# First attention: scores by row halves in 256-column blocks, projection by column halves, its bias as a row of ones

## The edit

Scores: the 12 heads become three groups of four, each a matmul of 64 rows and 256 columns: heads 0 to 3 in partitions 0 to 63, heads 4 to 7 and 8 to 11 in partitions 64 to 127. Each key block now holds two heads, one in each row half (head h and h + 4), so that `kbd` has 8 blocks instead of 12, and GpSimd fills 4 of them with a mask of two heads. The first group writes the second half of bank 0, the others bank 1. Projection: the part with 64 outputs runs as two matmuls of 256 columns in the two column halves. Its bias is row 64 of the weights' second part, against a row of ones in `oT`; VectorE then only adds. `KB` is 8, `HK` is 4.

```diff
+HK = DT // DH
+KB = 2 * HK
-        kbd = work(2 * IPT * NH * WIN, b=2, i=IPT, h=NH)
+        kbd = work(2 * IPT * KB * WIN, b=2, i=IPT, h=KB)
...
             sp.wait_ge(late_in, 64)
+            sp.wait_ge(gp_zero, 3)
+            for k in range(2):
+                col = _B["proj"].start + k
+                sp.dma_start(wproj[DT:DT + 1, 1, halves(k)], d["bcols"][0:KROWS[k], col:col + 1].rearrange("p o -> o p"),
+                             allow_slow_non_contiguous=True)\
+                    .then_inc(late_in, 16)
...
 def win_scores(i, b, p):
                 pe.wait_ge(w_sub.sem, w_sub.done(pair - 1))
-                for part in range(2):
+                pe.sem_inc(met_pe, 1)
+                for rows, part, at in ((slice(0, DT), 0, 0), (slice(DT, P), 0, 0), (slice(DT, P), 1, HK)):
+                    bank, lo = (0, HK * WIN) if rows.start == 0 else (1, at * WIN)
                     for r in range(2):
                         img = 2 * p + r
                         q = slice(WIN * img, WIN * img + WIN)
-                        o = slice(WIN * r, WIN * r + WIN)
-                        rr, h0, h1 = ((slice(0, P), 0, HM), (slice(DT, P), HM, NH))[part]
-                        mm = pe.matmul(PS[o, part, 0:(h1 - h0) * WIN].rearrange("p (h n) -> p h n", n=WIN),
-                                       qT[rr, b, part, q], kbd[rr, b, img, h0:h1, :], start=True, stop=True)
+                        o = PS[WIN * r:WIN * r + WIN, bank, lo:lo + HK * WIN].rearrange("p (h n) -> p h n", n=WIN)
+                        mm = pe.matmul(o, qT[rows, b, part, q], kbd[rows, b, img, at:at + HK, :], start=True, stop=True)
...
 def win_proj(i, b, u, ending=False):
                 for k in range(2):
-                    mm = pe.matmul(PS[0:KROWS[u], item.bank, :], w[k], oT[:, k, :], start=k == 0, stop=k == 1)
+                    if u == 0:
+                        mm = pe.matmul(PS[:, item.bank, :], w[k], oT[:, k, :], start=k == 0, stop=k == 1)
+                        continue
+                    for r in range(2):
+                        mm = pe.matmul(PS[DT * r:DT * r + DT, item.bank, 0:TT // 2], w[k],
+                                       oT[:, k, TT // 2 * r:TT // 2 * r + TT // 2], start=k == 0, stop=k == 1)
...
-            pe.wait_ge(w_zero, 4)
+            pe.wait_ge(w_zero, 5)
+            pe.wait_ge(late_in, 96)
...
 def win_shift(pair, p):
-                s = heads(PS[:, 0:2, :].rearrange("p b n -> p (b n)")[:, 0:NH * WIN])
+                s = heads(PS[:, 0:2, :].rearrange("p b n -> p (b n)")[:, HK * WIN:HK * WIN + NH * WIN])
...
 def win_drain_proj(i, b, k, ending=False):
-                x = XT[rr, k, bass.ds((2 * i + b) * TT, TT)]
-                dve.scalar_tensor_tensor(out=x, in0=PS[rr, item.bank, :], scalar=bc("proj", k, KROWS[k]), in1=x,
-                                         op0=ALU.add, op1=ALU.add).then_inc(item.drain.sem, 1)
+                parts = 1 + k
+                n = TT // parts
+                for r in range(parts):
+                    x = XT[0:KROWS[k], k, bass.ds((2 * i + b) * TT + n * r, n)]
+                    ins = dve.tensor_tensor(x, PS[KROWS[k] * r:KROWS[k] * r + KROWS[k], item.bank, 0:n], x, ALU.add)
+                ins.then_inc(item.drain.sem, 1)
...
 def win_spread(i, b):
-                for h in range(HM):
+                for h in range(HK):
                     ins = pool.tensor_scalar(kbd[:, b, :, h, :], kraw.rearrange("p (i n) -> p i n", i=IPT),
-                                             kmask[:, h:h + 1], None, ALU.mult)
+                                             kmask_half[:, h:h + 1], None, ALU.mult)
...
             pool.wait_ge(w_zero, 4)
+            pool.memset(oT[DT:DT + 1, 1, :], 1.0).then_inc(w_zero, 1)
+            pool.wait_ge(w_zero, 5)
             win_spread(0, 0)
```

More of the change, by code:

```diff
@@ L360, in build @@
         qbias = work(1)
-        kbias = work(HM)
+        kmask_half = work(HK)
         kbias2 = work(NH - HM)
@@ L1274, in win_tails @@
                     else:
-                        mine = DT // DH + op - 1
-                        ins = act.activation(kbd[DT:P, b, :, HM + op - 1, :],
+                        mine = HK + op - 1
+                        ins = act.activation(kbd[DT:P, b, :, HK + op - 1, :],
                                              PS[DT:P, item.bank, :].rearrange("p (i n) -> p i n", i=IPT), ACT.Identity,
@@ L1535, in _ @@
             dve.tensor_scalar(qbias, qk[:, 0:1], float(DH) ** -0.5, None, ALU.mult).then_inc(consts_ready, 1)
-            dve.tensor_tensor(kbias, kmask, qk[:, 1:2].broadcast_to([P, HM]), ALU.mult).then_inc(consts_ready, 1)
-            dve.tensor_tensor(kbias2, kmask[:, DT // DH:HM], qk[:, 2:3].broadcast_to([P, NH - HM]), ALU.mult)\
+            dve.tensor_tensor(kmask_half, kmask[:, 0:HK], kmask[:, HK:HM], ALU.add).then_inc(consts_ready, 1)
+            dve.tensor_tensor(kbias2, kmask[:, HK:HM], qk[:, 2:3].broadcast_to([P, NH - HM]), ALU.mult)\
                 .then_inc(consts_ready, 1)
@@ L1677, in win_drain_proj @@
             def win_drain_proj(i, b, k, ending=False):
-                rr, item = slice(0, KROWS[k]), win_item_proj(i, b, k, ending)
+                item = win_item_proj(i, b, k, ending)
                 dve.wait_ge(*item.filled())
-                x = XT[rr, k, bass.ds((2 * i + b) * TT, TT)]
-                dve.scalar_tensor_tensor(out=x, in0=PS[rr, item.bank, :], scalar=bc("proj", k, KROWS[k]), in1=x,
-                                         op0=ALU.add, op1=ALU.add).then_inc(item.drain.sem, 1)
+                parts = 1 + k
[4 more added lines that the diff above has]
+                ins.then_inc(item.drain.sem, 1)
             def win_tile_dve(i, b, first=False, more=True):
```

## What the kernel has to compute

```python
def sparse_attn(y):                       # y: (64 images, 64 tokens, 192)
    qkv = (y @ qkv_w + qkv_b).reshape(B, nW, WIN, 3, NH, dh)
    q, k, v = (qkv[:, :, :, 0], qkv[:, :, :, 1], qkv[:, :, :, 2])
    scores = jnp.einsum('bwqhd,bwkhd->bwhqk', q, k) * dh ** (-0.5)
    a = jax.nn.softmax(scores, axis=-1)
    o = jnp.einsum('bwhqk,bwkhd->bwqhd', a, v).reshape(B, N, D)
    return o @ proj_w + proj_b            # the caller adds the identity
```

## Where the time went without the edit

| | |
|---|---|
| time, median of 3 runs | 1366.3 us (1366.18 to 1366.97) |
| profiled execution | 1370.06 us, span 1368.3 us |
| granted TensorE clock, mean | 0.967 |
| TensorE matmul busy | 1259.9 us (92%) |
| VectorE, ScalarE, GpSimd busy | 583.2, 581.2, 495.3 us |
| span 360 to 378 us (attention): TensorE, VectorE, ScalarE, GpSimd busy | 16.95, 10.70, 9.05, 10.39 us |

### One profiled run, no edit

How to read it: one execution, slowest core, us unless ns; L and a number is a source line. 1 busy time by engine, 2 the same in 40 slices (tenths; PEclk the granted TensorE clock), 3 DMA queues, 4 the chain that set the end, 5 groups by cost and what they waited for, 6 DMA issues and landing times.

```text
span 1368.3 us, 21718 instructions
## 1 busy us (share of the span) xinstructions
PE 1259.9 (92%) x7106; PEld 925.3 (68%) x7106; DVE 583.2 (43%) x1475; ACT 581.2 (42%) x1180; POOL 495.3 (36%) x414
## 2 busy tenths in 40 slices
PE   5989997799998999999899999999999999999980
PEld 5977886455654688888787888886555555555550
DVE  3573553455655466577727322222222222222224
ACT  0115553455564455544543322223444444444433
POOL 1343443767562244323024576000333333333330
PEclk9999998899999999999999999999999999999995
DMA  9390000000000200000000544504222222222226
GB/s 314 133 270 18 1 1 0 0 1 1 0 0 1 86 0 0 1 1 1 2 1 12 201 160 156 150 25 168 42 41 41 40 41 42 41 42 42 41 24 187
DMA packets 55759, 79.66 MB, mean 58 GB/s; under 512 B 5472, under 2 KB 49792, under 8 KB 52480
## 3 DMA queue, kind: packets, MB, share of 16 engines
q1 hardware_dynamic: 38528, 56.58, 13.3%
q0 software_dynamic: 14624, 14.36, 7.0%
q10 hardware_dynamic: 2528, 7.62, 1.7%
HBM read 50.03 MB, written 28.51 MB: 57 GB/s over the span
## 4 chain that ended last, share of the span: by engine, by line
PE 67%; issue 5%; DVE 4%; ACT 3%; DMA 1%; POOL 1%; ACTq 0%; SPq 0%; POOLq 0%; DVEq 0%
PE PS L1065 10%; PE PS L1122 10%; PE PS L1144 9%; PE PS L1130 6%; PE PS L1076 6%; PE PS L713 4%; PE PS L793 3%; PE PS L1137 3%; PE PS L725 2%; PE PS L766 2%; PE PS L728 2%; PE PS L834 2%; PE PS L815 2%; PE PS L802 1%; PE PS L776 1%
## 5 line engine op out<-in xcount | busy, mean ns | idle before, releaser
L2203 POOL DMA_INDIRECT acc_rows<-mem x79 | 123.0, 1557 | 360.8 <-DVE mem L1978 188.7
L1969 DVE TENSOR_TENSOR mem<-mem,PS 128x512 f32<-128x512 f32 x79 | 54.3, 688 | 286.3 <-ACT mem L1477 286.3
L1122 PE MATMUL PS<-mem 128*128 x316 | 161.8, 593 | 0.9 <-ACT mem L1467 0.9
L1065 PE MATMUL PS<-rows_split,shared_split 128*128 128x512 f32 x640 | 162.2, 402 | 0.0
L1144 PEld LDWEIGHTS PS<-mem 128*128 128x128 f32 x632 | 100.5, 189 | 60.1 <-issue 60.1
L1065 PEld LDWEIGHTS PS<-rows_split,shared_split 128*128 128x128 f32 x640 | 118.4, 188 | 21.5
L713 PE MATMUL PS<-x_split,ff_split 128*128 128x512 f32 x480 | 129.3, 401 | 2.1 <-issue 2.1
L1607 DVE TENSOR_TENSOR ff_inner<-mem,ff_inner 128x512 fp32r<-128x512 f32 x96 | 78.9, 822 | 109.1 <-ACT ff_inner L1241 108.9
L1144 PE MATMUL PS<-mem 128*128 x632 | 123.8, 339 | 0.8 <-ACT mem L1472 0.8
L1472 ACT COPY mem<-PS 128x512 f32<-128x512 f32 x79 | 46.2, 585 | 169.6 <-PE PS L1137 169.6
L713 PEld LDWEIGHTS PS<-x_split,ff_split 128*128 128x128 f32 x480 | 91.1, 190 | 24.8 <-issue 3.2
(11 more groups left out here) (294 smaller groups left out, 2216.8 us busy)
## 6 DMA issues: line engine op xcount, KB each, us to landing
mem<-in_experts SPq DMA_DIRECT2D x12, 1152.0 KB, 9.9
mem<-in_patches SPq DMA_DIRECT2D x8, 1536.0 KB, 7.4
sorted_rows<-mem SPq DMA_DIRECT2D x1, 7742.0 KB, 33.1
mem<-sorted_rows SPq DMA_DIRECT2D x79, 98.0 KB, 1.9
mem<-in_experts ACTq DMA_DIRECT2D x4, 1152.0 KB, 9.4
acc_rows<-mem SPq DMA_DIRECT2D x8, 384.0 KB, 3.2
mem<-acc_rows SPq DMA_DIRECT2D x8, 384.0 KB, 6.9
out_dram<-mem SPq DMA_DIRECT2D x8, 384.0 KB, 2.6
```

The lines of the kernel that those rows point to most:

```text
L1065: mm = pe.matmul(PS[:, 2 + 2 * (m % 2) + g, :], shs[:, w, g, P * m:P * m + P], sx[:, b, x, :], start=i == 0, stop=i == 4)
L1122: pe.matmul(PS[:, 2 * g + b, :], exT[:, b, 0, :], mem[:, bass.ds(w + MI * g, MI)], start=True, stop=False)
L2203: pool.indirect_dma_start(ACC, bass.IndirectOffsetOnAxis(ap=tokidx[:, b:b + 1], axis=0), ey[:, b, :], None, compute_op=ALU.add).then_inc(e ...
```

## Forecast, written ahead of the run

TensorE was taken to set the pace in the first attention. Scores 13.0, projection 6.9 and first spread 6.2, less 0.5 for the memset, gave 25.6 us less: 1341 us, range 1335 to 1350.

## Measured

Faster: a run takes 1.8% less time than it did.

The changed kernel takes 1342.8 us (median; 1340.64 to 1344.12) beside 1366.6 us before (1366.18 to 1370.94): 23.8 us less, a ratio of 0.9818 with a 95% interval of 0.98 to 0.9836. Its profiled execution has a span of 1340.8 us beside 1368.3 us.

The account below looks back on a forecast made before the run.

Parts of the forecast that it names:

- Quadrants: First attention's scores: all four quadrants of TensorE's array overlap, so a pair takes about 1.07 us, 0.52 less.
- Projection: 64-row projection, 1.93 us, becomes two column halves of about 1.07 us: 8 times 0.86, 6.9 us less.
- First spread of keys: Attention's start: GpSimd's first spread needs four operations, not eight; 6.2 us goes from the end of TensorE's 7.0 us wait.
- added memset: A memset added by the change gives back about 0.5 us of the saving.
- VectorE's drain: VectorE's drain stays about as long: the bias leaves it, and one half becomes two smaller operations.
- How many pairs' scores count: Of four pairs per tile only the third loses its saving, behind ScalarE's unbroken work; 25 of 32 pairs keep it, 13.0 us.
- The other side that the prediction named: Quadrants do not overlap: scores 2.6 us, 1.0 more per pair, no projection gain, about 1393 us; chance of slower 0.04.

## Afterwards

### Why the prediction was nearly right

**Quadrants: right, and the main cause.** The prediction took the four quarters of TensorE's array, two row halves by two column halves, to run side by side, so that a pair's scores would last as long as the two rounds of 256 columns in the busier row half: 1.07 us, 0.52 less. They last 1.02 to 1.05 us where they took 1.49 to 1.59. That is the largest share of the 23.8 us, 12.3 us by the subtraction below. Repeating a matmul in the two quadrants that have only one round left the time at 1343.0 us beside 1342.8; repeating one in the two that have two rounds added 0.41 to 0.44 us to each pair's scores and took 1351.0 us. So in this kernel the fuller row half sets the length of the scores. The Trainium skill, TensorEngine Tiling (Array Packing), section Tiling Modes, says that tiles are independent and can run matmuls in parallel; the first of these two runs agrees (16 records in 1.02 to 1.07 us where 12 took 1.02 to 1.05).

**Projection: right.** The prediction had 0.86 us less in each of eight tiles, 6.9 us. With the second part of the projection made one matmul of 512 columns per contraction part again the kernel took 1348.6 us, 5.8 more by the medians, and the tile 0.82 us more by the trace; the matmuls went from 1.93 to 1.08 us.

**First spread of keys: right.** The spread is GpSimd's filling of the key blocks. The prediction took 6.2 us from TensorE's wait of 7.0 us for it at the start, less 0.5 us for an added memset, and nothing from GpSimd's halved work later. From the first queries to the first scores it took 6.3 us less, and the wait ahead of the queries grew by 0.7 us. With eight operations per spread again the kernel took 1348.5 us, its first scores 6.2 us later and its steady tile unchanged (22.74 beside 22.76 us).

**VectorE's drain: right.** The prediction let it stay about as long. The part with 64 outputs takes 0.85 us in two operations where it took 0.74 in one, the other part 0.69 where it took 0.75, and neither stands in the chain of a steady tile.

**How many pairs' scores count: the step that missed.** The prediction let three pairs of four keep their saving (25 of 32, 13.0 us). It saw that the third pair's is lost, since ScalarE works without a break from the second pair's exp to the key tails (heads 8 to 11 of the next tile) that the projection waits for; that held, and TensorE's wait there grew from 1.05 to 1.41 us. It missed the first pair's, having taken VectorE to have slack in most of the tile. Behind those scores TensorE turns (transposes) the heads of the third pair of the tile before, and for that it needs VectorE's norm (the division by the row sums), which stands in VectorE's order behind eight copies of values, 0.36 us each. Timeline before, then after:

```profile
398.29 0.36 DVE L1673 TENSOR_TENSOR mem<-PS,mem 128x192 f32<-128x192 f32 x1
398.70 0.33 PE L824 MATMUL PS<-mem 128*128 128x128 f32 x1
...
377.96 0.33 PE L832 MATMUL PS<-mem 128*128 128x128 f32 x1 [0.46 <-DVE mem L1687]
```

Before the change the norm ended at 398.65 and the turn began at 398.70: no wait to be seen, and no slack. With shorter scores the turn waits 0.46 us. With the norm moved ahead of the last four copies, nothing else changed, the tile fell from 22.76 to 22.10 us. So in the steady tile two pairs keep their saving: 0.57 + 0.54 + 0.85 is 1.96 us, and the five steady tiles fell from 124.10 to 114.03 us, 2.01 each; the prediction had 3 x 0.52 + 0.86, 2.42 us. Over the five that is 10.1 us where 12.1 were forecast.

**Luck at both ends.** Ahead of the five steady tiles, from the first scores on, and behind them, up to the second feed-forward, the traces give 8.5 us, where the forecast's share is 7.8 (ten pairs and three projections). In these 8.5 us are about 1.6 that the prediction did not have, from two places at a low granted clock, so that the sum came out only 1.8 us short is in part luck. The very first pair's scores, at 0.50 before and 0.52 after, gave 1.04 us instead of 0.52. In the last tile, at 0.57 and 0.64, both parts of the projection together took 6.58 us before and 4.64 after (from 420.74 to 425.38), 1.94 less where 0.86 were forecast:

```profile
445.93 6.58 PE L834 MATMUL PS<-mem 128*128 128x512 f32 x8 [0.71 <-ACT mem L1263]
...
420.74 3.51 PE L843 MATMUL PS<-mem 128*128 128x512 f32 x4 [0.71 <-ACT mem L1277]
424.18 1.20 PE L846 MATMUL PS<-mem 128*64 128x256 f32 x8
```

**The shares.** The medians put 5.8 us to the projection and 5.7 to the first spread. The remaining 12.3 of 23.8 us are the scores, by subtraction, with the memset's cost already taken off. No run undid the scores alone, and single runs of one kernel lie up to 5.1 us from its median, so these shares are rough.

The other side that the prediction named, 1393 us with quadrants that take turns, needed 2.6 us for a pair's scores; the measured 1.02 to 1.05 us rule it out.

The Trainium skill, on the same page, section Performance Considerations, warns that after a fourfold speedup of TensorE the copies out of PSUM may become the bottleneck. The trace agrees in part: the scores became 1.5 times as fast (1.59 to 1.05 us) and TensorE is still the busiest engine (92%), but both places where it now waits in a steady tile stand behind work that reads PSUM, VectorE's copies of values (0.46 us) and ScalarE's tails (1.41 us).

### What to carry to other kernels

Where a matmul uses half of the rows or of the columns, try independent matmuls in the free quadrants, and count the rounds of the fullest one: here a repeated matmul that filled the others up to that count cost 0 to 0.02 us per pair. Before multiplying a saving by the number of its places, walk one period in each place to the next point where the engine could wait, and look for a producer that ends just as it is needed: no wait in the old trace does not mean slack, as the norm that ended 0.05 us ahead of its turn showed. A helper engine's halved work counts only where something waits for it, here once, at the start.

### What the runs showed that was not expected

TensorE's clock at the attention's start costs an estimated 3 us there. The windows view of the kernel before (us of span, then each engine's busy time, and behind the fifth, POOL, the granted clock): in the wait for the spread the clock falls, and the first 7.5 us of matmuls behind it run at 0.50, the lower of the two levels.

```profile
242.40:249.30 6.90, 0.00 (x0) 0.00 (x0) 1.42 (x4) 0.00 (x0) 6.70 (x5) 0.57 0.00 0
249.30:256.80 7.50, 7.44 (x18) 3.76 (x18) 1.91 (x2) 1.53 (x2) 1.16 (x2) 0.50 0.00 0
```

After the change TensorE stood still for 1.2 us there instead of 7.0, behind an earlier pause of 2.0 us for ScalarE, and its clock was low all the same:

```profile
239.70:240.90 1.20, 0.03 (x1) 0.00 (x0) 1.09 (x4) 0.00 (x0) 1.04 (x1) 0.69 0.00 0
240.90:247.20 6.30, 6.25 (x22) 3.97 (x22) 2.25 (x3) 1.53 (x2) 1.09 (x2) 0.52 0.00 0
```

The 7.5 us before hold one pair's scores and one group of queries and keys, which take 1.59 and 2.51 us on the chain of a steady tile, at a granted clock of 1.00; the difference, 3.4 us, is an estimate of what the clock cost. After the change the same work takes 6.3 us beside 1.02 + 2.51, so 2.8 us. The first pair's scores alone took 3.02 us before and 1.98 us after at the low clock: they gave back 1.04 us, about twice a pair's saving at the full clock.
